# Turning the attention context round: probabilities split in two f16 halves and held stationary, with GpSimd, ScalarE and VectorE work reordered around it

### What does this kernel compute?

```python
# x: (8, 512, 256) f32; 16 heads of 64; 8 experts with 1024 hidden columns
h = layernorm(x) * (1 + ca) + sa
q, k, v = split(h @ wqkv)
q, k = rope(q) / 8, rope(k)
probs = softmax(q @ k.T + causal)          # per head, 512 x 512
x = x + ga * ((probs @ v) @ wo)
h = layernorm(x) * (1 + cb) + sb
x = x + gb * sum((silu(h @ Wg[e]) * (h @ Wu[e])) @ Wd[e] for e in range(8))
```

### What was edited?

The context product now takes blocks of 128 x 128 probabilities as the stationary operand and the values as the moving one, so queries are its rows. Probabilities and values are split into f16 halves: ScalarE casts the high halves, GpSimd subtracts for the low halves of the probabilities after it has masked the diagonal blocks (now next to each other in `p32`, one instruction). One column of ones beside the values gives the sums; VectorE takes a reciprocal of 128 x 4 and scales; TensorE transposes the rows of two heads back. The row maxima are scaled by ScalarE to a small f16 tile, broadcast as the stationary operand against a constant diagonal. Parts of the normalisation and modulation move from VectorE to ScalarE, and the order of the steps within a head changes.

```diff
 def scores_qk(b, h, qt):
-    ready(pe, max_done, TT * (H * b + h) + qt - 1)
-    # into bank[qt % 2]
+    if qt == 0: ready(pe, max_done, TT * hh)
+    if qt == 2: ready(pe, ctx_split, CC * b + turned_by(h - 1))
+    if qt == 3: pe.wait_ge(max_done, TT * hh + 2)
+    to = row_scores(qt)      # qt 0, 1, 3 in bank 1, qt 2 in bank 0
...
-def scores_kq(b, h, kt):
-    nc.tensor.matmul(to, k_stack[:, par, i, rows], q_stack[:, par, i, 0, kt * P:], start=True, stop=False)
-    nc.tensor.matmul(to, k_stack[:, par, i, rows], q_stack[:, par, i, 1, kt * P:], start=False, stop=False)
-    last = nc.tensor.matmul(to, ones15[:], neg_max[:, h % 2, kt * P:], start=False, stop=True)
+def scores_kq(b, h):
+    def lower(to, qt, stop):
+        cap = row_cap[:, h % 2, qt:qt + 1].to_broadcast([P, P])
+        return nc.tensor.matmul(to, cap, neg_unit[:], start=False, stop=stop)
+    for kt in range(TT):                       # diagonal blocks
+        for part in range(2):
+            nc.tensor.matmul(bank[2][:, rows], k_stack[:, par, i, rows], q_stack[:, par, i, part, rows], ...)
+    pe.wait_ge(cap_done, hh + 1)
+    for qt in range(TT):
+        last = lower(bank[2][:, qt * P:(qt + 1) * P], qt, qt == TT - 1)
+    for kt in range(TT - 1):                   # later blocks, the same with q[:, (kt + 1) * P:]
...
 def context(b, h):
-    pe.wait_ge(mask_done, hh + 1)
+    pe.wait_ge(p_hi_done, 2 * hh + 2)
+    pe.wait_ge(p_lo_done, hh + 1)
     ready(pe, ctx_done, hh)
     for kt in range(TT):
-        last = nc.tensor.matmul(bank[5][:, kt * P:], v32[:, par, kt * HG + i, :],
-                                p32[:, h % 2, WOFF[kt]:WOFF[kt] + S - kt * P], ...)
+        vh, vl = v_hi[:, par, kt * HG + i, 0:D + 1], v_lo[:, par, kt * HG + i, :]
+        for p_part, values, first in ((p_hi, vh, True), (p_hi, vl, False), (p_lo, vh, False)):
+            for qt in range(kt, TT):
+                at = block_at(kt, qt)
+                last = nc.tensor.matmul(bank[5][:, qt * VW:qt * VW + values.shape[1]], p_part[:, h % 2, at:at + P],
+                                        values, ...)
+def context_columns(b, h, t):                  # once per two heads
+    pe.wait_ge(ctx_done, H * b + h + 1)
+    pe.wait_ge(max_done, t)
+    for tt in range(TT):
+        last = nc.tensor.transpose(bank[0][:, tt * P:(tt + 1) * P], ctx_rows[:, (h // 2) % 2, tt, :], ident32[:])
...
 # TensorE, one head: context moves from behind scores_kq to behind the projection
+    context_columns(...)      # h % 4 == 0
     scores_qk(b, h + 1, 0); scores_qk(b, h + 1, 1)
     scores_kq(b, h)
-    context(*before(b, h))
     scores_qk(b, h + 1, 2); scores_qk(b, h + 1, 3)
     proj / output / transposes
+    context(*earlier(b, h, 1))
+    context_columns(...)      # h % 4 == 1
...
 # VectorE, one head
-    maxima(b, h + 1, (0, 1))
     residual / modulate / values / rotate      # one of them, by h % 4; now gated, values_lo or rotate
-    maxima(b, h + 1, (2, 3))
-    finish_context(*before(b, h)); split_context(*before(b, h))
+    context_lo(*earlier(b, h, 3))              # even h
+    maxima(b, h + 1, range(TT))
+    finish_context(*earlier(b, h, 2))
...
 # ScalarE, one head
     exponents(b, h)                            # now also waits for p_lo_done of the head before the last
-    reciprocals(*before(b, h))
-    diagonals(b, h + 1)
+    later_hi(b, h)                             # p_hi[:, S:] <- p32[:, S:]
+    cap(b, h + 1)                              # row_cap <- row_max / MAX_UNIT, 128 x 4
+    diagonal_hi(b, h)                          # after mask_done: p_hi[:, 0:S] <- p32[:, 0:S]
...
 # GpSimd, one head, after rotate_sum and rotated_lo as before
     mask(b, h)                                 # now one affine_select of 128 x 512, after the first exponential
+    probabilities_lo(b, h)                     # p_lo[:, S:], then p_lo[:, 0:S] <- p32 - p_hi
```

More of the change, by code:

```diff
@@ L63 @@
 LOG_EXP_SET = 6
-WOFF = [0, 512, 896, 1152]
+ROFF = [512, 896, 1152]
 PW = 1280
+VW = D + 2
 MASKED = -2.0 ** 15
@@ L524, in values_turn, with earlier, turned_by, value_rows @@
                 return 2 if isinstance(b, int) and b == 0 else turn(b - 1, H - HG)
-            def before(b, h):
-                return (b, h - 1) if h else (b - 1, H - 1)
+            def earlier(b, h, by):
+                return (b, h - by) if h >= by else (b - 1, H + h - by)
+            def turned_by(h):
+                return 2 * (h // HG) - (1 if h % HG < 2 else 0)
             def rope_no(b, n, what):
                 return 2 * (G * b + n) + what
[L532 to L538, removed]
+            def value_rows(v, par, half):
+                return v[:, par, 2 * HG * half:2 * HG * (half + 1), 0:D]
+            def value_source(banks, half):
+                return banks[half][:].rearrange("p (i n) -> p i n", n=D)
+            def row_scores(qt):
+                if qt < 2:
+                    return bank[1][:, qt * P:(2 * qt + 1) * P]
+                return bank[qt - 2][:, 0:(qt + 1) * P]
+            def block_at(kt, qt):
+                return kt * P if kt == qt else ROFF[kt] + (qt - kt - 1) * P
             with nc.Block() as block:
@@ L623, in scores_qk @@
                             pe.wait_ge(k_stacked, STACK * (G * b + h // HG + 1))
-                        ready(pe, max_done, TT * (H * b + h) + qt - 1)
-                        nc.tensor.matmul(bank[qt % 2][:, 0:(qt + 1) * P], q_stack[:, par, i, 0, qt * P:(qt + 1) * P],
+                        if qt == 0:
+                            ready(pe, max_done, TT * hh)
+                        if qt == 2:
+                            ready(pe, ctx_split, CC * b + turned_by(h - 1))
+                        if qt == 3:
+                            pe.wait_ge(max_done, TT * hh + 2)
@@ L626, in scores_qk @@
+                        to = row_scores(qt)
+                        nc.tensor.matmul(to, q_stack[:, par, i, 0, qt * P:(qt + 1) * P],
                                          k_stack[:, par, i, 0:(qt + 1) * P], start=True, stop=False)
-                        nc.tensor.matmul(bank[qt % 2][:, qt * P:(qt + 1) * P], ident_unit[:], max_mask[:],
+                        nc.tensor.matmul(to[:, qt * P:], ident_unit[:], max_mask[:],
                                          start=False, stop=True).then_inc(s_full, 1)
-                    def scores_kq(b, h, kt):
+                    def scores_kq(b, h):
@@ new lines, in scores_kq @@
+                        ready(pe, exp_done, 3 * (hh - 1) + 1)
+                        for kt in range(TT):
+                            rows = slice(kt * P, (kt + 1) * P)
+                            for part in range(2):
+                                nc.tensor.matmul(bank[2][:, rows], k_stack[:, par, i, rows], q_stack[:, par, i, part, rows],
+                                                 start=kt == 0 and part == 0, stop=False)
+                        pe.wait_ge(cap_done, hh + 1)
+                        for qt in range(TT):
+                            last = lower(bank[2][:, qt * P:(qt + 1) * P], qt, qt == TT - 1)
@@ new lines, in scores_kq @@
+                        last.then_inc(st_full, 1)
+                        for kt in range(TT - 1):
+                            rows = slice(kt * P, (kt + 1) * P)
+                            later = slice((kt + 1) * P, S)
+                            at = 0 if kt == 0 else ROFF[kt] - ROFF[1]
+                            to = bank[3 if kt == 0 else 4][:, at:at + (3 - kt) * P]
+                            if kt < 2:
+                                ready(pe, exp_done, 3 * (hh - 1) + 2 + kt)
+                            for part in range(2):
+                                nc.tensor.matmul(to, k_stack[:, par, i, rows], q_stack[:, par, i, part, later],
+                                                 start=part == 0, stop=False)
+                            for qt in range(kt + 1, TT):
+                                last = lower(to[:, (qt - kt - 1) * P:(qt - kt) * P], qt, qt == TT - 1)
+                            if kt != 1:
+                                last.then_inc(st_full, 1)
@@ L656, in context @@
                         for kt in range(TT):
-                            last = nc.tensor.matmul(bank[5][:, kt * P:], v32[:, par, kt * HG + i, :],
-                                                    p32[:, h % 2, WOFF[kt]:WOFF[kt] + S - kt * P],
-                                                    start=kt == 0, stop=kt == TT - 1)
-                        last.then_inc(pv_full, 1)
+                            vh, vl = v_hi[:, par, kt * HG + i, 0:D + 1], v_lo[:, par, kt * HG + i, :]
[3 more added lines that the diff above has]
+                                    last = nc.tensor.matmul(bank[5][:, qt * VW:qt * VW + values.shape[1]], p_part[:, h % 2, at:at + P],
+                                                            values, start=first and qt == 0,
+                                                           stop=kt == TT - 1 and p_part is p_lo)
```

(183 more changed lines are left out.)

70 lines of the change are left out of this document (29 added, 41 removed).

### Where does the old version spend its time?

How to read it: one execution, slowest core, us unless ns; L and a number is a source line. 1 busy time by engine, 2 the same in 40 slices (tenths; PEclk the granted TensorE clock), 3 DMA queues, 4 the chain that set the end, 5 groups by cost and what they waited for, 6 DMA issues and landing times.

```text
span 3176.2 us, 44712 instructions
## 1 busy us (share of the span) xinstructions
PE 3003.0 (95%) x15376; PEld 1566.1 (49%) x15376; DVE 1969.1 (62%) x3474; ACT 993.8 (31%) x1782; POOL 772.0 (24%) x1193
## 2 busy tenths in 40 slices
PE   3799999999999769999999999999999999999999
PEld 3456666566566534444444444444444444444444
DVE  7666776776666556656555656655655665665565
ACT  3465656656555511111111111111111111111112
POOL 3254544444444211201111111110210210120110
PEclk8899999999999979999999999999999999999999
DMA  3333323232323220010010010010010010000002
GB/s 132 100 95 85 105 82 107 80 106 74 107 85 96 87 100 0 0 41 0 0 41 1 0 40 1 0 40 2 0 40 1 0 40 1 0 6 35 0 0 93
DMA packets 93150, 144.68 MB, mean 46 GB/s; under 512 B 6352, under 2 KB 54480, under 8 KB 92880
## 3 DMA queue, kind: packets, MB, share of 16 engines
q1 hardware_dynamic: 93008, 142.64, 14.6%
HBM read 100.67 MB, written 41.94 MB: 45 GB/s over the span
## 4 chain that ended last, share of the span: by engine, by line
PE 63%; issue 0%; DVE 0%; DVEq 0%; ACT 0%; ACTq 0%
PE bank L76 21%; PE bank L77 21%; PE bank L78 21%; DVE x_all L1307 0%; PE bank L1183 0%; DVEq L1090 0%; ACT yT L1210 0%; DVE acc L1233 0%; DVEq L1302 0%; DVEq L1307 0%; ACT silu_t L1195 0%; ACTq L1200 0%; DVEq L1304 0%; ACT L1193 0%; ACTq L1210 0%
## 5 line engine op out<-in xcount | busy, mean ns | idle before, releaser
L1220 DVE SCALAR_TENSOR_TENSOR mid<-bank,mid_scale,silu_t 128x512 f32<-128x512 f32 x512 | 384.1, 750 | 781.2 <-PE bank L78 781.2
L1191 ACT ACTIVATE silu_t<-bank,g_unscale 128x512 f32<-128x512 f32 x512 | 352.6, 689 | 1644.9 <-PE bank L78 1644.9
L743 DVE TENSOR_REDUCE row_max<-bank 128x1 f32<-128x128 f32 (+3 forms) x512 | 227.7, 485 | 300.9 <-PE bank L628 298.8
L76 PE MATMUL bank<-hT_hi,w_even 128*128 (+1 forms) x1024 | 390.2, 381 | 14.9 <-ACT silu_t L1195 8.3
L1225 DVE TENSOR_TENSOR mid_lo<-mid,mid_hi 128x512 f16<-128x512 f32 x512 | 384.1, 750 | 17.6
L77 PE MATMUL bank<-hT_lo,w_even 128*128 (+1 forms) x1024 | 390.2, 381 | 0.0
L78 PE MATMUL bank<-hT_hi,w_even 128*128 (+1 forms) x1024 | 390.1, 381 | 0.0
L76 PE MATMUL bank<-hT_hi,w_odd 128*128 (+1 forms) x1024 | 388.1, 379 | 0.0
L77 PE MATMUL bank<-hT_lo,w_odd 128*128 (+1 forms) x1024 | 388.1, 379 | 0.0
L78 PE MATMUL bank<-hT_hi,w_odd 128*128 (+1 forms) x1024 | 388.1, 379 | 0.0
L657 PE MATMUL bank<-p,v 128*128 128x512 f32 (+3 forms) x1024 | 310.8, 447 | 12.9 <-POOL p L1016 12.9
(11 more groups left out here) (175 smaller groups left out, 4726.6 us busy)
## 6 DMA issues: line engine op xcount, KB each, us to landing
rows<-qk_split SPq DMA_DIRECT2D x64, 512.0 KB, 3.0
w_even<-rows SPq DMA_DIRECT2D x128, 256.0 KB, 4.4
w_even<-rows SPq DMA_DIRECT2D x128, 128.0 KB, 2.6
w_f<-wg SPq DMA_DIRECT2D x10, 1024.0 KB, 5.0
w_f<-wu SPq DMA_DIRECT2D x10, 1024.0 KB, 7.1
w_f<-wd SPq DMA_DIRECT2D x10, 1024.0 KB, 9.6
x_all<-x SPq DMA_DIRECT2D x8, 512.0 KB, 9.0
x_t<-x SPq DMA_DIRECT2D x8, 512.0 KB, 5.9
```

The costliest lines, as they stand in the source:

```text
L76: nc.tensor.matmul(out, s[0], m[0], start=first, stop=False)
L743: nc.vector.tensor_reduce(row_max[:, h % 2, qt:qt + 1], bank[qt % 2][:, 0:(qt + 1) * P], AX.X, ALU.max).then_inc(max_done, 1)
L1191: nc.scalar.activation(silu_t[:, j % RING], g_bank[j % 2][:], ACT.Silu, scale=g_unscale[:, p:p + 1]).then_inc(silu_done, 1)
L1220: nc.vector.scalar_tensor_tensor(mid32[:, j % 2], u_bank[j % 2][:], mid_scale[:, p:p + 1], silu_t[:, j % RING], ALU.mult, ALU.mult).then_i ...
```

### What were the times without the change?

| what | before |
|---|---|
| median of 3 runs | 3177.71 us (3174.77 to 3184.2) |
| profiled execution | 3177.96 us, span 3176.2 us |
| TensorE busy in the span | 3003.0 us (95%) |
| VectorE, ScalarE, GpSimd busy | 1969.1, 993.8, 772.0 us |
| mean granted TensorE clock | 0.979 of full speed |

### What was expected?

TensorE, busy 906.97 of 960 us, was taken to set the attention loop's pace; 0.5 us less work per head, less 0.2 us of stalls, leaves 0.3 us times 128 heads, about 40 us: 3135 us, range 3060 to 3200.

### What happened to the run time?

About level: a run takes 0.44% less time than it did.

The changed kernel takes 3166.78 us (median of 6 runs, 3160.36 to 3171.17), the kernel before 3180.28 us in the runs beside it: a ratio of 0.9956, 95% interval 0.9941 to 0.9971. It is faster by 13.5 us, where about 40 us, to 3135 us, were forecast.

What follows compares the result with a forecast made beforehand.

Steps and rivals of the forecast that it cites:

- TensorE's work: Attention loop: TensorE sets the pace, and its work falls by 0.5 us per head, 0.2 at the dear end.
- thirty f16 matmuls: Context product on TensorE: 64 or 65 columns each, likeliest 0.045 us apart, 1.35 us per head, at most 1.65.
- The transposes: TensorE in the attention loop: four added f32 transposes per two heads, about 0.35 us per head.
- 2.7 us per head for the low halves: GpSimd: low halves of 1,280 elements add 2.7 us to 3.5, about 6.2 of 7.3 us per head.
- a wash on ScalarE: ScalarE: four scaled copies of 390 ns are swapped for two casts of about the same sum.
- no stall of TensorE by GpSimd: Attention loop: GpSimd stays under TensorE, with a whole head of slack before the context needs the low halves.
- the term for TensorE's stalls: Attention loop: VectorE rotates before the maxima, the fourth score tile waits for two rotations; short stalls of 0.2 us per head.

### Why was the prediction wrong?

The kernel became 13.5 us faster (3166.78 us, ratio 0.9956, interval 0.9941 to 0.9971), where about 40 us were forecast. TensorE's work was rightly said to set the pace and to shrink; what TensorE would come to wait was put far too low. That the kernel became faster at all is partly luck: TensorE saved 137 us where the forecast had 0.5 us per head, 64 us, and with 64 us the losses below would by the account have made it slower.

**What bounds the kernel.** The forecast took TensorE as the engine that sets the pace in the attention stage. That held: with TensorE's loop over batches written out, adding 1.3 us of TensorE work to each head lengthened the kernel by 107.5 us (3124.14 to 3231.67 us), two thirds of what was added.

**The context product.** The forecast gave thirty f16 matmuls with a fresh stationary block each 1.35 us in place of 2.2 us, for want of a row with 64 columns. They start 0.03 us apart and take 0.9 us. The transposes were put at 0.35 us per head and take 0.23. Both terms were too dear: TensorE's work fell by 1.07 us per head, 137 us in all, instead of 0.5. For up to 64 moving columns the Trainium skill ("TensorE: Matmul & The Clock Gate", section "Back-to-back issue gap") states an issue floor of about 25 ns, in a table that leaves the weight loads out. The distance of 0.03 us, weight load included, is close to it.

**GpSimd and ScalarE.** The forecast of 2.7 us per head for the low halves (2.9 measured), of a wash on ScalarE (1.5 us of casts for 1.6 us of scaled copies), and of no stall of TensorE by GpSimd held: GpSimd ends none of TensorE's listed waits after.

**The step that failed: the term for TensorE's stalls, 0.2 us per head or 26 us in all, taken from the new order of VectorE's steps alone.** Waits for other engines grew by 46 us (79.3 to 125.4 us). Some 33 us of this, 0.26 us per head, are short stalls like those that were forecast: for the context rows and their low halves, which now pass through VectorE and ScalarE before TensorE may go on, and for the modulation that went to ScalarE (3.7 us once per batch). The other 13 us fall at the end of the stage, where TensorE waits 9.2 and 16.0 us for the last context rows and waited 12.5 us before. The larger miss was a wait for no engine at all, for which the term had nothing: 46.5 us.

**The main cause of the small gain: TensorE starves for instructions where its loop jumps back.** Five times the changed kernel has a gap of 8.7 to 10.1 us there, 46.5 us in all. With that one loop written out, and nothing else changed, it took 3124.14 us, 42.6 us less, 1.85% under the kernel before. That is near the 3135 us that were forecast, but through two misses that nearly cancel: 73 us more saved on TensorE, and waits for other engines 56 us longer than in the kernel before (135.5 us) beside a lower clock. The same edit in the kernel before moved 3182.69 to 3177.55 us. The jump itself was there before: the branch took 3.6 us when it jumped and 83 ns when it fell through. It was hidden, because the sequencer met it with 2.2 us of f32 context and the next scores still queued. The change put the context last in the pass, behind a wait of 1.4 us that empties the queue, and made it 0.9 us long, so nothing covers the jump (5.1 us); which of these three counts most was not tried. With 5 us of added matmuls queued behind it the kernel took 3168.99 us, no more than without them, and 10 us of idle time at a jump became 4.4 us.

The Trainium skill ("Runtime: NRT & Kernel Launch", section "Instruction fetch mechanics") says: "Branching breaks sequential prefetch." It states that a taken branch to a page that is not at hand has to wait for a DMA to bring it. The rows agree: 5.1 us taken, 83 ns not taken, two packets on the instruction queue within 1.5 us of each taken branch, and the gaps vanish with the jumps.

**The clock.** In the 4.2 us behind a gap the granted clock was 0.53, which is near the lower level, 1.2 GHz, after 10 us without a matmul. Over the stage it was 0.94 instead of 0.98, but that mean counts the idle gaps too (0.52 in one of them), in which a lower clock costs nothing. An estimate of the cost is busy time x (1 - granted clock), summed over stretches of 1 us from 140 to 1180 us: 38.3 us after and 24.1 before, so 14 us more. With the loop written out it is 28.7 us. The forecast left the clock out.

**The account** is then 137 us of work saved, less 46 of waits, 46.5 of gaps and 14 of clock: some 30 us, where 13.5 were measured. Of the difference 9 us are idle stretches that are too short for the list of waits: from 140 to 1160 us TensorE idles for 188.8 us, of which the list has 179.5, and in the kernel before for 87.6, all of it listed. Some 8 us are not accounted for.

What stays open: why a second part of 3 to 5 us follows the branch, between the first weight load and the first transpose, in the changed kernel and not in the one before. A third packet of instructions came 6.5 to 8 us behind each branch, in this second part, while data transfers kept the DMA engines over 90% busy; so a second fetch, held up by them, is likely, but it was not tried.

### What carries over to other kernels?

Small matmuls with a fresh stationary block were cheap here: at 64 columns each took 0.03 us, so an f16 split in three passes cost less than half of one f32 product (0.9 us for 2.2, or 1.13 us with the transposes that it needs). When a change makes the last work of a loop pass shorter, or puts a wait right before the jump, look at what is still queued when the sequencer meets the branch; a gap at the head of the pass with no releaser is the sign, and writing the loop out for one engine tells its price. A mean clock over a stage counts idle time as well; what the clock costs is read from busy time. An engine's saved time counts only as far as no other wait ends later: here two thirds of it.

### What did the runs show of the hardware?

- A jump of TensorE's sequencer took 3.4 to 5.2 us and a branch that fell through 83 ns; at the jumps of the changed kernel a second stall of 3.7 to 5.1 us followed.
- In the changed kernel two packets on the instruction queue came within 1.5 us of each taken branch and a third after 6.5 to 8 us; writing the loop out took the total from 144 to 127 packets.
- Some 5 us of queued f32 matmuls ran through such a jump at no cost in time (3168.99 us with them, in one run, and 3166.78 without).
- f16 matmuls of 64 or 65 columns, each with its own 128 x 128 stationary block, started 0.03 us apart; those of 128 columns 0.05 to 0.06.
